# The stack of query parts in three transfers instead of six, from a DRAM layout that goes block by block

### What does this kernel compute?

```python
q = (x @ Wq + bq).reshape(b, s, 4, 4, 16)          # groups, heads of a group, features
k = (x @ Wk + bk).reshape(b, s, 4, 16); v = (x @ Wv + bv).reshape(b, s, 4, 16)
scores = einsum('bghqd,bgkd->bghqk', q, k) / sqrt(16)
scores = where((i - 128 >= j) | (i < j), -1e9, scores)
att = einsum('bghqk,bgkd->bghqd', softmax(scores), v) @ Wo + bo
x = layernorm(x + att)
x_prev = x shifted by one token
r = sigmoid((mu_r * x + (1 - mu_r) * x_prev) @ W_r.T)
k = square(relu((mu_k * x + (1 - mu_k) * x_prev) @ W_k.T))
out = layernorm(x + r * (k @ W_v.T))
```

### What does the change do?

The DRAM tensor of the query parts is laid out with the part next to the 128 rows instead of outermost. The rows of a stack are put in another order: query parts 0, 1, 2 | 0, 1 | 0 beside key parts 0, 0, 0, 1, 1, 2 (the same six pairs). So 48, 32 and 16 rows of a stack are each contiguous in rows of DRAM, and a stack of queries takes three transfers with the same runs of 2 KB. The spill still takes one transfer for each part, and the keys still take six transfers for a stack. The semaphore counts follow.

```diff
-Q_PART = (0, 0, 0, 1, 1, 2)
-K_PART = (0, 1, 2, 0, 1, 0)
-NREP = len(Q_PART)
+Q_RUNS = (3, 2, 1)
+K_PART = (0, 0, 0, 1, 1, 2)
+NREP = sum(Q_RUNS)
...
-    q_dram = nc.dram_tensor("q_parts", [2, PARTS, SB_BLKS, QCH, P, BLK], BF16, kind="Internal").ap()
+    q_dram = nc.dram_tensor("q_parts", [2, SB_BLKS, QCH, PARTS, P, BLK], BF16, kind="Internal").ap()
...
-    STACKS = 16 * NREP
+    K_STACKS = 16 * NREP
+    Q_STACKS = 16 * len(Q_RUNS)
...
                 for a in range(PARTS):
-                    sp.dma_start(q_dram[par, a, :, m].rearrange("j p t -> p j t"),
+                    sp.dma_start(q_dram[par, :, m, a].rearrange("j p t -> p j t"),
                                  parts[:, 1 + m, a, :].rearrange("p (j t) -> p j t", t=BLK)).then_inc(s_spill_q, 16)
...
-                for rep in range(NREP):
-                    sp.dma_start(qs[rep * DH:(rep + 1) * DH, par, lo:hi].rearrange("d j (m x) g t -> d (j m) (x g t)", m=QCH),
-                                 q_dram[par, Q_PART[rep], lo:hi].rearrange("j m (d y) t -> d (j m) (y t)", d=DH)
+                for i, n in enumerate(Q_RUNS):
+                    row = sum(Q_RUNS[:i]) * DH
+                    sp.dma_start(qs[row:row + n * DH, par, lo:hi].rearrange("r j (m x) g t -> r (j m) (x g t)", m=QCH),
+                                 q_dram[par, lo:hi, :, 0:n].rearrange("j m a (d y) t -> (a d) (j m) (y t)", d=DH)
                                  ).then_inc(done, 16)
...
-                for rep in range(NREP):
-                    act.dma_start(qs[rep * DH:(rep + 1) * DH, 0, 0].rearrange("d (m x) g t -> d m (x g t)", m=QCH),
-                                  q_dram[0, Q_PART[rep], 0].rearrange("m (d y) t -> d m (y t)", d=DH)
+                for i, n in enumerate(Q_RUNS):
+                    row = sum(Q_RUNS[:i]) * DH
+                    act.dma_start(qs[row:row + n * DH, 0, 0].rearrange("r (m x) g t -> r m (x g t)", m=QCH),
+                                  q_dram[0, 0, :, 0:n].rearrange("m a (d y) t -> (a d) m (y t)", d=DH)
                                   ).then_inc(s_stack0, 16)
```

More of the change, by code:

```diff
@@ L367, in start @@
                     stack_k(0, 0, rep)
-                sp.wait_ge(s_stack0, STACKS)
+                sp.wait_ge(s_stack0, Q_STACKS)
                 stack_q(0, 0, False, s_stack)
@@ L584, in window_copy @@
                     if j == 0:
-                        act.wait_ge(s_stack_k, s * STACKS + STACKS)
+                        act.wait_ge(s_stack_k, s * K_STACKS + K_STACKS)
                     if t == 0:
@@ L809, in tile_q @@
                 if j == 0:
-                    dve.wait_ge(s_stack0, s * STACKS + STACKS)
+                    dve.wait_ge(s_stack0, s * Q_STACKS + Q_STACKS)
                 elif j == 1:
-                    dve.wait_ge(s_stack, s * STACKS + STACKS)
+                    dve.wait_ge(s_stack, s * Q_STACKS + Q_STACKS)
                 nc.vector.tensor_copy(q_tiles[0:ROWS, j % 2].rearrange("r n (h q) -> r n h q", q=SUB),
```

### What does the profiler show before the change?

The page is one execution under the profiler, slowest core; times in us unless marked ns, Lnnn a source line. Parts: engine busy times, 40 slices in busy tenths (PEclk is TensorE's granted clock), DMA queues, the critical chain, the costliest instruction groups (busy, mean ns, idle before and its releaser), DMA issues.

```text
span 402.2 us, 8213 instructions
## 1 busy us (share of the span) xinstructions
PE 371.8 (92%) x2356; PEld 227.9 (57%) x2356; DVE 330.9 (82%) x856; ACT 341.2 (85%) x694; POOL 286.2 (71%) x480
## 2 busy tenths in 40 slices
PE   7786799999999999999999999999999998998974
PEld 3343245666666665566566666566656665665552
DVE  7644776899889997999889987999889998997664
ACT  3362899999989999899999999899989999986743
POOL 2430476887688876887789868887788777877833
PEclk9898799999999999999999999999999999999998
DMA  8569439722774329621764439621953345000001
GB/s 319 127 140 137 87 99 142 175 53 55 91 180 90 82 58 163 154 67 53 106 167 90 106 56 187 120 55 53 121 124 77 96 68 79 15 16 15 20 22 39
DMA packets 50893, 39.24 MB, mean 98 GB/s; under 512 B 33697, under 2 KB 42401, under 8 KB 50721
## 3 DMA queue, kind: packets, MB, share of 16 engines
q1 hardware_dynamic: 50416, 37.93, 46.5%
q10 hardware_dynamic: 432, 0.79, 0.7%
HBM read 26.38 MB, written 12.06 MB: 96 GB/s over the span
## 4 chain that ended last, share of the span: by engine, by line
PE 41%; DVE 16%; DMA 14%; ACT 13%; issue 7%; SPq 6%; POOL 1%; DVEq 0%; POOLq 0%; ACTq 0%
DMA qs<-q_parts 13%; PE av_ps L1127 8%; PE score_ps L1110 7%; PE gen L1214 5%; PE gen L1145 5%; PE max_ps L1094 4%; ACT probs L579 4%; SPq L340 4%; PE proj_ps L1039 3%; DVE neg_max L821 3%; DVE mix L862 3%; ACT windows L597 2%; DVE stats L840 2%; ACT x L617 2%; PE proj_ps L1094 2%
## 5 line engine op out<-in xcount | busy, mean ns | idle before, releaser
L432 POOL TENSOR_SCALAR_AFFINE_SELECT probs<-probs 128x512 f32<-128x512 f32 x252 | 164.0, 668 | 64.2 <-ACT probs L579 62.8
L579 ACT ACTIVATE probs<-score_ps 128x512 f32<-128x512 f32 x252 | 142.8, 593 | 20.6 <-PE score_ps L1110 20.2
L821 DVE TENSOR_REDUCE neg_max<-max_ps 128x3 f32<-128x480 f32 x144 | 87.8, 632 | 11.4 <-PE max_ps L1094 11.1
L597 ACT COPY windows<-ks 96x640 bf16<-96x640 bf16 x128 | 89.3, 726 | 1.7 <-DMA ks<-k_parts 1.5
L1110 PE MATMUL score_ps<-qs,ks 98*128 98x512 bf16 x252 | 88.0, 388 | 2.4 <-ACT probs L579 2.2
L1127 PE MATMUL av_ps<-probs,vals 128*32 128x512 f32 x488 | 59.2, 601 | 0.0
L862 DVE SCALAR_TENSOR_TENSOR mix<-diff,first,x_t 128x128 f32<-128x128 f32 x128 | 51.1, 441 | 3.3 <-POOL diff L460 3.2
L1094 PE MATMUL max_ps<-windows,q_tiles 128*128 128x160 bf16 x416 | 49.8, 237 | 4.0 <-issue 3.9
L1094 PEld LDWEIGHTS max_ps<-windows,q_tiles 128*128 128x128 bf16 x416 | 35.8, 99 | 23.3 <-issue 8.8
L439 POOL TENSOR_TENSOR rstd<-var,minus_half 128x1 f32<-128x1 f32 x64 | 35.7, 557 | 11.8 <-DVE var L845 11.6
L1110 PEld LDWEIGHTS score_ps<-qs,ks 98*128 98x128 bf16 x252 | 21.4, 98 | 39.0 <-issue 26.6
(11 more groups left out here) (100 smaller groups left out, 616.2 us busy)
## 6 DMA issues: line engine op xcount, KB each, us to landing
qs<-q_parts SPq DMA_DIRECT2D x48, 192.0 KB, 6.5
q_parts<-parts SPq DMA_DIRECT2D x48, 128.0 KB, 2.3
x_t<-x_feat SPq DMA_DIRECT2D x8, 512.0 KB, 9.5
x_in<-x_nat SPq DMA_DIRECT2D x8, 512.0 KB, 4.1
out<-out_t SPq DMA_DIRECT2D x32, 128.0 KB, 1.9
ks<-k_parts SPq DMA_DIRECT2D x42, 80.0 KB, 3.1
qs<-q_parts SPq DMA_DIRECT2D x42, 64.0 KB, 2.2
k_parts<-parts SPq DMA_DIRECT2D x8, 192.0 KB, 3.0
```

Of the source, the lines that this page charges most:

```text
L432: nc.gpsimd.affine_select(out=v, in_=v, compare_op=ALU.is_ge if i % 2 else ALU.is_gt, fill=0.0, base=0, pattern=[[0, HPG], [sign, BLK]], c ...
L579: nc.scalar.activation(probs[:, buf, i], score_ps[i % 2][:, :], ACT.Exp, scale=SCALE).then_inc(s_exp, 1)
L597: nc.scalar.copy(windows[0:ROWS, j % 2, g:g + n], sliding).then_inc(s_window, 1)
L821: nc.vector.tensor_reduce(neg_max[:, TPB * i:TPB * i + n], max_bank(t, j, i)[:, 0:n * TILE_KEYS].rearrange("p (n k) -> p n k", k=TILE_KEYS ...
```

### What were the times without the change?

| | before |
|---|---|
| time, median of 3 (lowest to highest) | 407.42 us (405.6 to 407.69) |
| profiled execution: its own time, span | 403.91 us, 402.2 us |
| TensorE, VectorE, ScalarE, GpSimd busy | 371.8, 330.9, 341.2, 286.2 us |
| DMA: packets, MB, mean rate | 50893, 39.24, 98 GB/s |
| chain that ended last: PE, DVE, DMA, ACT | 41%, 16%, 14%, 13% |
| of it the DMA qs<-q_parts | 13% |
| qs<-q_parts, blocks 1 to 3 (192.0 KB) | 48 issues, median 6.5 us to landing |
| qs<-q_parts, block 0 (64.0 KB) | 42 issues on SyncE, median 2.2 us |

### Did it help?

New time over old: 0.9838, so faster.

With the change the kernel takes 400.52 us (median of 4 runs, 398.9 to 401.82) against 407.56 us (4 runs of before, 405.6 to 409.09): ratio 0.9838, 95% interval 0.9802 to 0.9873, about 6.6 us less. The profiled execution took 399.96 us with a span of 398.2 us; that of before, 403.91 us, was among the quickest of its kernel, so the two traces show only 4.0 of the difference.

A forecast was written before the change was run, and what follows sets the result against it. The prediction took the kernel to wait for the query stack where the change acts, its rate limited by the partitions written. 3.5 us at the start plus 2 in the steady part, 5.5 off 407.42, gave 402.0 us, range 398.5 to 406.5.

The forecast's parts named there:

- 3.5 us at the start: At the kernel's start, the earlier query stack shortens VectorE's 4.57 us and TensorE's 3.65 us waits: 3.5 us counted.
- the rate depends on the width of the destination: Query stack transfers: DMA rate follows SBUF partitions written, 104 GB/s for 16 and 189 for 32 by the skill.
- they count nothing: On SyncE, the issues saved by three fewer transfers per stack count nothing beside the other gains.
- Its rival: Engines take 48 partitions sixteen at a time, rate stays 113 GB/s: 407 to 410 us; same 0.17, slower 0.07.
- the rate rises to 180 GB/s and the stack lands 3.9 us earlier: Query stack at the start: rate up from 113 to some 180 GB/s, so landing about 3.9 us earlier.
- the first block's stack at nothing, as hidden: At the start, the first block's query stack is hidden behind the window copies, so no gain was counted.
- 2 us in the steady part: Steady part: most of seven copies' 10.2 us waits go, but TensorE waits only 2.9 + 2.7 us: 2 us counted.

### Why was the prediction right in sum and wrong in its terms?

The main cause of the gain: from the second superblock on, a transfer of the query stack writes 48, 32 or 16 SBUF partitions instead of 16, the stack of blocks 1 to 3 lands earlier (in one superblock 10.1 us after its first issue instead of 11.8, some 1.3 us earlier on average over seven), and VectorE and behind it TensorE wait for it less: VectorE 1.6 us instead of 10.2 from 70 to 340 us, TensorE for VectorE 0.8 instead of 2.9 + 2.7. With the wide transfers in that part alone the kernel took 398.96 us, ratio 0.9816 (0.9767 to 0.9864); with them in the first superblock alone it took 407.88, ratio 1.0002 (0.9965 to 1.0039).

**The forecast of 402.0 us against 400.52.** Direction and sum hold (5.5 us forecast, about 6.6 measured), but by luck: of its two terms, 3.5 us at the start and 2 us behind it, one was far too high and the other far too low.

**That the rate depends on the width of the destination: right.** Six transfers of 16 rows on the new layout took 407.06 us, ratio 0.9985 (0.9949 to 1.0020), so it isn't the layout. Six wide ones took 397.87 us, ratio 0.9781 (0.9737 to 0.9826), so it isn't the number of issues, of which the prediction said that they count nothing. Its rival was that the engines work through 48 partitions sixteen at a time at the old rate. While the 48-row transfer is ahead, the trace comes near it (mostly 128 to 148 GB/s, before 109 to 143); it falls by the 200 to 233 GB/s behind that transfer and by the kernel with six wide ones, whose stack lands 8.4 us after its first issue.

**That the rate rises to 180 GB/s and the stack lands 3.9 us earlier: too high for three transfers.** It lands 1.7 us earlier in the superblock at 147 us and some 1.3 us on average. The trace has 128 to 148 GB/s while the 48-row transfer is ahead, and 200 to 233 only behind it. The Trainium skill, "SBUF — State Buffer", section "Door 1: The DMA port swizzle", has a reason why 48 need not be three times 16: partitions 32 to 47 share the ports of 0 to 15. From its 104 GB/s for 16 partitions an estimate is 156 GB/s for 48, since two thirds of the bytes go through those ports, and it gives 189 for partitions 0 to 31; the trace agrees with the order of both, while its rates lie below the first (128 to 148 GB/s) and above the second (200 to 233). No run here tells ports from partitions.

**3.5 us at the start: failed.** The prediction took VectorE's wait of 4.57 us and TensorE's 3.65 us for the second block's stack as time to be had, with that stack 3.9 us earlier. It was ready 9.95 us after its first issue instead of 10.41, and the copy behind the wait came 0.35 us earlier (36.93 instead of 37.28). The prediction had divided the whole 10.4 us by the rate; in the kernel after, the bytes move only from about 28 to 35.5 us of the time from 26.98 to 36.93. It had also put the first block's stack at nothing, as hidden. A second transfer was on the way beside it, the first stack of keys. With a narrow first stack of queries the first window copy of the keys starts at 25.06, 25.13 and 24.97 us (before, the change with that stack narrow, and the wide transfers from the second superblock on only), and once, with six narrow transfers on the new layout, at 25.80; with three wide transfers it starts at 26.20, and at 26.19 with the wide transfers in the first superblock alone. The first maxima come 1.9 us later, with them the next transfers in SyncE's queue, and TensorE waits 2.12 us for the transfer of the next maxima. In this pair of traces the kernel after is 1.5 us behind when the second superblock's first copy begins. In time the start comes out at nothing, within about 1.6 us to either side.

**2 us in the steady part: too low.** The prediction saw the right bound, the 2.9 + 2.7 us in which TensorE waited for VectorE, and then counted a third of it, with no row to support the cut. Between the copies that mark the second and the last superblock the trace is 5.6 us shorter (273.9 instead of 279.5), and TensorE's idle time from 70 to 340 us falls from 6.55 to 2.31 us. With the steady part alone changed, 0.0184 of 406.25 us is 7.5 us. The traces of the two half changes show as much: between the same copies it is 273.7 us with the steady part wide and 281.1 with only the first superblock wide, 7.4 less, so the profiled execution of before was a quick one in this stretch. Of the 7.4 us TensorE's idle time is 5.5 and its busy time, with as many matmuls, 1.9; why the busy time is shorter isn't shown.

### What carries over to other kernels?

Where several small transfers fill neighbouring rows of one SBUF tensor and the DMA rate during them is far below that of a 128-row transfer in the same queue, lay the source out so that one transfer covers more rows; the gain is in the rows that are written at once, not in the issues saved. Price a shorter transfer by the idle time of the busiest engine behind it: over seven superblocks the steady pipeline gave back 5.6 to 7.4 us, where TensorE had waited 2.9 + 2.7 us for VectorE. At a start look for a second transfer that is on the way at the same time, since the changed one can hold it back, and count only the time in which bytes move as shortened by a higher rate.

### What did the runs show of the hardware that was not expected?

Cutting each wide transfer in two, with twice the issues, made the stack land sooner: 8.4 us after the first issue, against 10.1 with three and 11.8 with six narrow ones, at 146 to 241 GB/s over most of it. That halves let transfers to different partitions overlap more would fit, but it wasn't tried by itself. Between three and six wide transfers the times are 400.52 and 397.87 us, with intervals of the ratio to before that overlap, so this is not shown as a gain in time.

Beside three wide transfers of queries the first stack of keys landed later than beside six narrow ones: the copy that waits for it began at 26.20 and 26.19 us, against 25.06, 25.13, 24.97 and once 25.80; beside six wide ones it began at 25.58. Why is not settled: the bytes are the same.
